# Attention of layer 0 with its keys 13 units behind its rows, and the turn of the rows merged with the router's product

## What was changed

In attention 0 the keys run 13 units behind the rows instead of 11, and the stage has two more steps. The idle matmuls of the lead-in go, and there each head's two row scores are issued together. The values are projected in unit 1 and the maxima turned in unit 3 (they were in units 3 and 1); the four steps of the maxima's split stand behind the first four heads of the next batch; the sums are copied in unit 6 instead of 4, and their Ln and Exp are issued in units 0 and 2 instead of both in unit 0. In both routers one matmul per tile of 128 tokens, by 136 columns (the identity and the router's weights beside it), replaces a transpose and a product by 8 columns; its results are copied three tiles at a time through three banks, 136 wide, and the logits are read from the copy.

```diff
+TURNED = D + 8
...
         AHEAD = 4
-        XT = (3, 7)
+        XT = (3, 6, 7)
+        TURNS = [range(3 * h, min(3 * h + 3, TILES)) for h in range(-(-TILES // 3))]
+        TAKEN = [len(TURNS[n::2]) for n in range(2)]
         A_PST, A_PSO, A_PSM = 3, 6, 7
         A_UNITS = 8 * BATCH
-        A_LAG = 11
         def u_bank(q):
 
             return 4 + (q % 4 if q < 4 * STEPS else q % 2)
 
-        NORM_STEPS = {8 * (b + 3) + 2 if b < BATCH - 2 else 8 * (b + 2) + 6: b for b in range(BATCH)}
-        OUT_STEPS = {8 * (b + 3) + 7 if b < BATCH - 3 else 8 * (b + 3) + 3 if b < BATCH - 2 else 8 * (b + 2) + 7: b
+        NORM_STEPS = {8 * (b + 3) + (4 if b < BATCH - 2 else 0): b for b in range(BATCH)}
+        OUT_STEPS = {8 * (b + 3) + 7 if b < BATCH - 3 else 8 * (b + 3) + (5 if b < BATCH - 2 else 1): b
                      for b in range(BATCH)}
         SPREAD_BY_DMA = BATCH - 2
-        SPREAD_STEPS = {8 * (b + 2) + 5: b for b in range(SPREAD_BY_DMA, BATCH)}
-        INVERT_STEPS = {8 * (b + 3) if b < BATCH - 2 else 8 * (b + 2) + 5: b for b in range(BATCH)}
-        RESIDUAL_STEPS = {8 * (b + 4) + 2 if b < BATCH - 3 else 8 * (b + 3) + (5 if b < BATCH - 2 else 1): b
+        SPREAD_STEPS = {8 * (b + 2) + 7: b for b in range(SPREAD_BY_DMA, BATCH)}
...
             def project_qk(b):
-                if b:
+                if b >= 2:
+                    pe.wait_ge(a_m, b - 1)
+                elif b:
                     pe.wait_ge(a_va, b)
                 pe.wait_ge(ln_out, LNO + 9 + b // BPC)
                 x = N[:, b * SEQ:(b + 1) * SEQ]
@@ -389,10 +399,10 @@
             ln(LN_ATTN, H, lambda k: pe.wait_ge(ln_out, LNO + k + 1), first_batch)
 
             def project_v(b):
-                if b:
-                    pe.wait_ge(a_m, b)
+                if b >= 4:
+                    pe.wait_ge(a_att, b - 3)
                 else:
-                    pe.wait_ge(a_k, 1)
+                    pe.wait_ge(a_k, b + 1)
                 for n in range(2):
                     m = nc.tensor.matmul(PS[:, A_PSM, n * D:(n + 1) * D], N[:, b * SEQ + n * P:b * SEQ + (n + 1) * P],
                                          wqkv[:, 2 * D:3 * D], start=True, stop=True)
@@ -402,10 +412,10 @@
 
 
                 pe.wait_ge(a_sp, b + 1)
-                if b >= 3:
-                    pe.wait_ge(a_att, b - 2)
+                if b + 1 < BATCH:
+                    pe.wait_ge(a_va, b + 2)
                 else:
-                    pe.wait_ge(a_k, b + 2)
+                    pe.wait_ge(a_att, BATCH - 3)
                 for n, block in enumerate((0, 1, 1)):
                     m = nc.tensor.matmul(PS[:, A_PSM, n * P:(n + 1) * P], mxs[:, block, :], identb[:, :],
                                          start=True, stop=True)
@@ -416,7 +426,7 @@
                 if b + 4 < BATCH:
                     pe.wait_ge(a_k, b + 5)
                 elif b == BATCH - 4:
-                    pe.wait_ge(a_va, BATCH)
+                    pe.wait_ge(a_m, BATCH - 1)
                 elif b == BATCH - 3:
                     pe.wait_ge(a_m, BATCH)
                 else:
@@ -496,27 +506,26 @@
                     pe.wait_ge(a_q, 4 * b + u // 2 + 1)
                 if keys_on:
                     minus_maxima(v)
-                if rows_on:
-                    row_scores(t, 0, False)
+                if rows_on and not keys_on:
+                    for n in range(2):
+                        row_scores(t, n, False)
+                        row_scores(t, n, True)
                 if keys_on:
+                    if rows_on:
+                        row_scores(t, 0, False)
                     key_scores(v, False)
-                if rows_on:
-                    row_scores(t, 1, False)
-                    row_scores(t, 0, True)
-                    row_scores(t, 1, True)
-                if keys_on:
+                    if rows_on:
+                        row_scores(t, 1, False)
+                        row_scores(t, 0, True)
+                        row_scores(t, 1, True)
                     key_scores(v, True)
-                if v < 0:
-                    idle(1, A_PSO, SEQ)
-                if t == 0:
-                    idle(2, A_PSO)
                 if v % 2 == 1 and 0 <= v // 2 - 1 < 4 * BATCH:
                     weigh(v // 2 - 1)
                 if t == A_STEPS - 1:
                     idle(3, 0)
-                if u == 1 and 1 <= b <= BATCH:
+                if u == 3 and 1 <= b <= BATCH:
                     transpose_maxima(b - 1)
-                if u == 3 and b < BATCH:
+                if u == 1 and b < BATCH:
                     project_v(b)
                 if u == 5 and b + 1 < BATCH:
...
 
-                def logits(k):
+                def route(k):
 
                     pe.wait_ge(ln_out, LNO + 8 * c["ln"] + k + 1)
-                    for n in range(4):
-                        m = nc.tensor.matmul(PS[:, 6, (4 * k + n) * 8:(4 * k + n + 1) * 8],
-                                             N[:, k * CH + n * P:k * CH + (n + 1) * P], c["rw"][:, :], start=True, stop=True)
-                    if k == NCH - 1:
-                        m.then_inc(q["logits"], 1)
-
-                def turn_rows(k):
-
-                    if k >= 2:
-                        pe.wait_ge(q["xt_odd" if k % 2 else "xt_even"], l * NCH // 2 + k // 2)
-                    for n in range(4):
-                        m = nc.tensor.transpose(PS[:, XT[k % 2], n * P:(n + 1) * P], N[:, k * CH + n * P:k * CH + (n + 1) * P],
-                                                ident[:, :])
-                    m.then_inc(q["xt"], 1)
-
-                def route(k):
-                    logits(k)
-                    turn_rows(k)
+                    for h in turned_by(k):
+                        if h >= 3:
+                            pe.wait_ge(q["xt_even" if h % 2 else "xt_odd"], l * TAKEN[(h - 3) % 2] + (h - 3) // 2 + 1)
+                        for i, t in enumerate(TURNS[h]):
+                            m = nc.tensor.matmul(PS[:, XT[h % 3], i * TURNED:(i + 1) * TURNED], N[:, t * P:(t + 1) * P],
+                                                 turnw[:, l, :], start=True, stop=True)
+                        m.then_inc(q["xt"], 1)
 
                 ln(c["ln"], X, c["ready_pe"], lambda k: route(k - 3) if k >= 3 else None, at=LN_AT3)
-                route(NCH - 3)
-                logits(NCH - 2)
-                logits(NCH - 1)
-                turn_rows(NCH - 2)
-                turn_rows(NCH - 1)
+                for k in range(NCH - 3, NCH):
+                    route(k)
 
                 def shared_in(j):
...
 
-            def invert_sums(b):
+            def log_sums(b):
                 if b < SPREAD_BY_DMA:
                     act.wait_ge(a_moved[b % 2], 64 * (b // 2 + 1))
                 else:
                     act.wait_ge(a_sh, b - SPREAD_BY_DMA + 1)
                 nc.scalar.activation(rec[:, :], rec[:, :], ACT.Ln).then_inc(a_inv, 1)
+
+            def exp_sums(b):
                 act.wait_ge(a_inv, 2 * b + 1)
                 nc.scalar.activation(rec[:, :], rec[:, :], ACT.Exp, scale=-1.0).then_inc(a_inv, 1)
 
@@ -946,11 +943,13 @@
                 b, u, v = t // 8, t % 8, t - A_LAG
                 if 0 <= v < A_UNITS:
                     exps(v)
-                if u == 1 and 1 <= b <= BATCH:
+                if u == 3 and 1 <= b <= BATCH:
                     copy_maxima(b - 1)
-                if t in INVERT_STEPS:
-                    invert_sums(INVERT_STEPS[t])
-                if u == 4 and b >= 2:
+                if t in LOG_STEPS:
+                    log_sums(LOG_STEPS[t])
+                if t in EXP_STEPS:
+                    exp_sums(EXP_STEPS[t])
+                if u == 6 and b >= 2:
                     keep_weighed(b - 2)
                 if u == 5 and b + 1 < BATCH:
...
-                    act.wait_ge(q["xt"], k + 1)
-                    nc.scalar.activation(rows[l][:, 4 * k:4 * k + 4, 0:D], PS[:, XT[1], :].rearrange("p (n d) -> p n d", d=D),
-                                         ACT.Copy).then_inc(q["xt_odd"], 1)
-
-                ln(c["ln"], lambda k: keep_rows(k - 4) if k >= 4 and k % 2 else None, at=LN_AT3, late=True)
-                keep_rows(NCH - 3)
-                keep_rows(NCH - 1)
+                    for h in turned_by(k):
+                        if h % 2:
+                            act.wait_ge(q["xt"], h + 1)
+                            t, n = TURNS[h][0], len(TURNS[h])
+                            nc.scalar.activation(rows[l][:, t:t + n, :],
+                                                 PS[:, XT[h % 3], 0:n * TURNED].rearrange("p (n d) -> p n d", d=TURNED),
+                                                 ACT.Copy).then_inc(q["xt_odd"], 1)
+
+                ln(c["ln"], lambda k: keep_rows(k - 4) if k >= 4 else None, at=LN_AT3, late=True)
+                for k in range(NCH - 4, NCH):
+                    keep_rows(k)
                 if l:
                     act.wait_ge(q["step"], 2)
```

(92 more changed lines are left out.)

## The program it belongs to

```python
h = _layernorm(x) * (1 + ca) + sa
xn = _ln(h, g_attn, b_attn)
qkv = xn @ qkv_w + qkv_b                       # 16 heads of 8
scores = where(causal, -inf, q @ k.T / sqrt(8))
attn = softmax(scores) @ v
attn = attn @ out_w + out_b
...
# layer 0: one of 8 experts per token, and a shared expert
idx = argmax(x_ @ router.T)
y = expert[idx](x_) + shared(x_)
...
# layer 1: one of 8, weighted by its probability
probs = softmax(x @ router_w); top1 = argmax(probs)
y = 2 * probs[top1] * routed[top1](x) + shared(x)
```

## The kernel as it stood

| | us |
|---|---|
| median of 3 runs | 1006.69 (1005.62 to 1007.31) |
| profiled execution | 1006.74 |
| its span | 1005.0 |
| TensorE busy | 931.5 (93%) |
| VectorE busy | 620.7 (62%) |
| ScalarE busy | 554.4 (55%) |
| TensorE's share of the chain that ended last | 81% |
| mean granted clock of TensorE | 0.978 |

### Its profile

How to read it: one execution, slowest core, us unless ns; L and a number is a source line. 1 busy time by engine, 2 the same in 40 slices (tenths; PEclk the granted TensorE clock), 3 DMA queues, 4 the chain that set the end, 5 groups by cost and what they waited for, 6 DMA issues and landing times.

```text
span 1005.0 us, 21539 instructions
## 1 busy us (share of the span) xinstructions
PE 931.5 (93%) x7391; PEld 600.4 (60%) x7391; DVE 620.7 (62%) x2056; ACT 554.4 (55%) x1075; POOL 460.5 (46%) x697
## 2 busy tenths in 40 slices
PE   8999999999989989999996898889997999999997
PEld 3567777777754223334642796456664644499995
DVE  4788888888824975872553454578772653344444
ACT  6536776767667554574521574567875622255551
POOL 1146777776741945640056464345452044323331
PEclk9999999999999998999998899999997999999999
DMA  6720000000001000030011336000000000121115
GB/s 209 245 75 13 9 11 13 12 9 13 13 32 64 0 0 1 0 132 36 1 38 43 86 94 195 8 2 1 3 1 1 1 30 29 36 59 47 51 30 178
DMA packets 38329, 45.82 MB, mean 46 GB/s; under 512 B 7840, under 2 KB 31648, under 8 KB 37360
## 3 DMA queue, kind: packets, MB, share of 16 engines
q1 hardware_dynamic: 33712, 35.13, 11.5%
q0 software_dynamic: 4512, 9.32, 2.8%
HBM read 31.19 MB, written 18.69 MB: 50 GB/s over the span
## 4 chain that ended last, share of the span: by engine, by line
PE 81%; DVE 6%; ACT 6%; issue 3%; DMA 2%; POOL 2%; SPq 0%; DVEq 0%; ACTq 0%; POOLq 0%
PE PS L686 5%; PE PS L703 5%; PE PS L693 5%; PE PS L444 5%; PE PS L486 5%; PE PS L637 4%; PE PS L340 4%; PE PS L639 4%; PE PS L646 4%; PE PS L457 4%; PE PS L349 3%; PE PS L546 2%; PE PS L813 2%; PE PS L437 2%; PE PS L794 2%
## 5 line engine op out<-in xcount | busy, mean ns | idle before, releaser
L922 ACT ACTIVATE pw<-PS 128x384 f32<-128x384 f32 x256 | 111.5, 488 | 70.8 <-PE PS L466 68.2
L1602 POOL TENSOR_SCALAR_AFFINE_SELECT pw<-pw 128x256 f32<-128x256 f32 x256 | 104.6, 432 | 74.5 <-ACT pw L922 72.3
L1200 DVE CUSTOM_DVE_ANT_0 PS<-PS,above 128x256 f32<-128x256 f32 x256 | 115.4, 451 | 31.7 <-PE PS L437 31.3
L1668 POOL DMA_INDIRECT token_rows<-xnb,slot_in x77 | 73.7, 958 | 104.3 <-ACT xnb L1028 104.3
L1654 POOL TENSOR_TENSOR XS<-XS,N 128x512 f32<-128x512 f32 x64 | 81.1, 1284 | 57.1 <-DVE N L1278 34.5
L444 PE MATMUL PS<-kf,qm 32*128 32x256 f32 x512 | 102.6, 426 | 0.5 <-POOL qm L1611 0.5
L1454 DVE TENSOR_TENSOR rsb<-sqb,PS 128x256 f32<-128x256 f32 (+1 forms) x77 | 42.5, 553 | 84.7 <-PE PS L693 84.1
L1202 DVE CUSTOM_DVE_ANT_0 PS<-PS,above 128x128 f32<-128x128 f32 x256 | 84.1, 328 | 0.0
L1624 POOL TENSOR_SCALAR_AFFINE_SELECT pw<-pw 128x256 f32<-128x256 f32 x128 | 55.9, 471 | 59.7 <-ACT pw L1073 59.7
L1611 POOL TENSOR_SCALAR qm<-qs,qmask 128x256 f32<-128x256 f32 x64 | 59.6, 933 | 44.2 <-ACT kf L903 44.2
L1011 ACT ACTIVATE sqb<-PS 128x512 f32<-128x512 f32 x48 | 28.7, 597 | 89.2 <-PE PS L637 89.2
(11 more groups left out here) (214 smaller groups left out, 2383.0 us busy)
## 6 DMA issues: line engine op xcount, KB each, us to landing
sorted_rows<-empty_rows_dram SPq DMA_DIRECT2D x2, 2535.0 KB, 14.9
slot_in<-sorted_rows SPq DMA_DIRECT2D x77, 65.0 KB, 1.9
N<-token_rows SPq DMA_DIRECT2D x16, 256.0 KB, 4.7
X<-xT_dram SPq DMA_DIRECT2D x8, 256.0 KB, 5.8
token_rows<-empty_rows_dram SPq DMA_DIRECT2D x1, 2048.0 KB, 24.8
ATT<-gate_dram SPq DMA_DIRECT2D x1, 2048.0 KB, 7.7
XS<-down_dram SPq DMA_DIRECT2D x1, 2048.0 KB, 13.1
H<-up_dram SPq DMA_DIRECT2D x1, 2048.0 KB, 8.2
```

Source lines behind the costliest of these rows:

```text
L922: nc.scalar.activation(pw[:, w % 2, j + n, :], PS[:, A_PST + (2 * v + n) % 3, 0:3 * P], ACT.Exp).then_inc(a_p, 1)
L1200: nc.vector.tensor_tensor_reduce(x[:, 0:SEQ], x[:, 0:SEQ], above[:, :], 1.0, -3e38, ALU.add, ALU.max, mx[:, t // 8 % 2, 1, j, g:g + 1])
L1602: m = nc.gpsimd.affine_select(x[:, :, SEQ * k:SEQ * k + P], x[:, :, SEQ * k:SEQ * k + P], [[0, 2], [1, P]], ALU.is_ge, 0.0, base=0, channe ...
L1668: nc.gpsimd.indirect_dma_start(token_rows[l][:, :], bass.IndirectOffsetOnAxis(slot_in[:, r, D:D + 1].bitcast(mybir.dt.int32), 0), slot_out ...
```

## A guess before measuring

It took TensorE to bound attention 0's steady part and layer 1's router, VectorE the filler-free lead-in and layer 0's router end. Terms -1.5 - 3 - 2 = -6.5 us gave 1000.2 us, range 995.5 to 1006.5.

## Measured

The edit cost 1.1% of the run time.

The changed kernel takes 1019.15 us (median of 9 runs) against 1007.0 us (10 runs): slower, ratio 1.011, 95% interval 1.0083 to 1.0137. The forecast was 1000.2 us. Three of the nine runs (1032 to 1036 us) were in a slower state of the chip, which the ratio leaves out and the median doesn't. The profiled execution has a span of 1019.6 us against 1005.0 us.

The account below looks back on a forecast made before the run.

Parts of the forecast that it names:

- its sum: Whole kernel: -1.5 us in attention 0's edges, -3 us in layer 1's router, -2 us in layer 0's, together -6.5 us.
- -1.5 us for a lead-in without idle matmuls: Attention 0's edges: eleven units cost 3 us less, two more units of lead-in and tail give back about 1.5 us.
- VectorE's own work would set the pace: Attention 0's lead-in: without filler, heads finished one by one, VectorE's work of about 1.27 us replaces 1.54 us a unit.
- its other side: Lead-in clock falls to half, attention loses 6 us, routers give back only 2 us: 1011 us; slower kernel given 0.10.
- a late Ln: Attention 0, in the slower case only: log of the sums late behind its four copies, within the 6 us loss.
- a short wait for the first exponential: Attention 0's steady batches, 14.8 us each: TensorE's one wait per batch moves from unit 1 to unit 3, not going.
- lead-in and tail: Attention 0's edges: two units longer each, losing overlap of rows and keys, yet -1.5 us net without filler.
- the merged matmuls: Both routers: four tiles as eight instructions of 136 columns; layer 1 gains about 3 us, layer 0 about 2 us.
- The price of a tile: Routers: four merged tiles take 0.95 to 1.3 us, against 0.79 us for logits and 0.49 us for turns per chunk.
- the fall of the clock to 0.53 behind the narrow matmuls: Routers behind the norm: clock stood at 0.53 behind the run of narrow matmuls; about 2.5 us to be saved there.
- layer 1, which was to gain 3 us: Layer 1's router: bound by TensorE, so the merged matmuls were to gain about 3 us.

## Looking back

### Why the prediction was wrong

It forecast 1000.2 us, faster; the kernel took 1019.15 us, slower. Two costs made it so, and neither was in its sum: TensorE's clock fell when the filler (the idle matmuls of the lead-in, whose results nobody reads) was gone, which lengthened the lead-in of attention 0 by 13.9 us, and ScalarE waited in every batch for the transfers of the sums, which cost 7.8 us from batch 1 to batch 15. Without the second the batches gain 6 us, as the run with only the Ln moved shows (200.6 us against 206.6 before).

**The filler.** The sum had -1.5 us for a lead-in without idle matmuls, where VectorE's own work would set the pace. Without them TensorE, waiting for VectorE to free a bank, was idle for 2.05 us to 43.7 us; its granted clock fell there to about half, the 1.2 GHz level, and stood there nearly all the time to 84 us. At that clock the rows, the projections and the first keys of the lead-in set the pace themselves: batch 1's maxima, the mark taken here for the lead-in's end, were copied at 88.11 us instead of 73.81. Taking the filler alone out of the kernel before made it 1017.39 us against 1006.96. Putting it back into the changed kernel brought the copy to 78.80 us and the time to 1014.09 us; with the other cost mended too, it is the step from 1011.5 to 1005.32 us. Both steps are smaller than the 9 us by which the lead-in shrank, and where the rest went is open. So the step of the sum that failed is that VectorE would set the pace at full clock; what the lead-in takes without filler at full clock no run shows. The prediction named this fall as its other side, at 1011 us, and gave a slower kernel a chance of 0.10: the mechanism was right, its chance and its price too small. It had attention 0 lose 6 us, a late Ln included; it lost 16.4, and the clock came back only at 84 us. The Trainium skill, "TensorE: Matmul & The Clock Gate", section "What's actually happening", says that the throttled state is the default and that activity releases it. The trace agrees on what the filler did (1.00 with it, 0.51 from 60 to 84 us without), but not on work alone releasing the clock: in those 24 us TensorE was busy for 21.90 and the clock stayed down.

**The transfers of the sums.** The prediction spoke of a late Ln (the logarithm by which ScalarE inverts the softmax sums) in half a sentence, as a part of its other side, and left it out of its sum. The sums are copied two units later than before, in unit 6, while their Ln kept its place in unit 0 of the next batch. Four transfers, issued some 0.6 us apart and landing 2.0 us (median) behind their issue, don't fit into what is left: by an estimate from those medians they take 3 x 0.6 + 2.0 = 3.8 us, and ScalarE was ready for the Ln 3.2 us behind the copy. That is the 0.6 us of the shortest waits; in the batch with 1.63 us the last transfer landed 3.0 us behind its issue. ScalarE waited 13.8 us for them in 14 waits, the exponentials of the next unit stood behind it in order, and TensorE behind those: its wait for exponentials grew from 8.1 to 18.0 us. Where the wait was 0.62 us the batch still took 14.57 us, where it was 1.63 us it took 15.5. With the Ln one unit later and nothing else changed the kernel fell from 1019.15 to 1011.5 us, and with the filler in it from 1014.09 to 1005.32 us: 7 to 9 us, and TensorE's wait fell to 8.8 and 8.9 us. The Trainium skill, "DMA: Bandwidth & Descriptors", section "Anatomy of one DMA — SWDGE (gpsimd) path", gives about 2.0 us of fixed cost whatever the size, for the path from GpSimd; here SyncE's queue shows the same 2.0 us for 32 KB.

**The steady batches.** The prediction took them for unchanged: the same matmuls, and a short wait for the first exponential that would move from one unit to another and not go. The wait did move and not go: TensorE waits 0.46 us behind the turned maxima in both orders. But where the transfers were in time a batch took 14.36 us against 14.82, about 6 us in all (200.6 against 206.6 us from batch 1 to batch 15), and that the prediction missed. The gain isn't in TensorE's waits for exponentials (8.1 us before, 8.8 and 8.9 with the Ln one unit later) but in its busy time, 13.83 us a batch against 14.30 for the same 227 matmuls. Two units got shorter: the one in which VectorE adds the values' bias (1.89 to 1.71 us) and the one that ends with the turn of the maxima (2.12 to 1.83). In both, before, a head's row scores started late, as VectorE had not yet reduced earlier ones and so not freed their bank. Three of its four steps of the maxima's split then stood in one block, and 0.98 us passed from the first to the next reduction; one at a time behind a head they hold up the next reduction by 0.1 to 0.2 us. The norm's step of 0.77 us, too, no longer stands one unit ahead of the values'. VectorE is busy for 12.12 us a batch instead of 12.85. So the likely cause is that VectorE's extra steps are spread out; this is argued from the traces and was not tried alone. The changed kernel spent this gain, and more, on the late transfers.

**The longer lead-in.** With both costs mended the kernel takes 1005.32 us, and with the routers' part alone on the kernel before it takes 1004.98. The attention's new order is then worth nothing on balance: 6 us gained in the batches, 5.0 us paid from the first row scores to batch 1's maxima (39.1 us against 34.1), some of it for the two units more, and 0.6 us at the end. The prediction had lead-in and tail, two units longer but without filler, gain 1.5 us. How much the order by head and the lag each cost was not tried apart.

**The routers.** The prediction gave the merged matmuls 5 us, most of it as time that TensorE saves; alone they gave 2 (1004.98 against 1006.96 us, at the edge of the noise). The price of a tile was about right (0.23 to 0.26 us, forecast 0.24 to 0.33, before 0.32), and the fall of the clock to 0.53 behind the narrow matmuls is gone (1.00). What failed is the step from TensorE's time to the chain: the logits used to be issued ahead of the last two chunks' turns, and now they come with the rows, through the copy. In layer 0 VectorE's first step on them begins 25.6 us behind the norm's first matmul in both kernels, in layer 1, which was to gain 3 us, 26.3 us instead of 26.7. In layer 0 only the steps behind it are shorter: the experts' table is ready 33.8 us behind that matmul instead of 35.3.

### What to carry to other kernels

A filler matmul may be what keeps the clock: before one is taken out, look at how long TensorE will stand waiting there, and price the whole stretch until the clock is back, not only the work that the filler displaced. When a copy that feeds transfers is moved later, move its reader by as much, and count issue spacing and landing time of all the transfers between them; on ScalarE, which kept the order here, a late reader became a wait for everything behind it. Look, too, whether small steps of an engine that frees banks stand in one block: spread out, they are the likely source of 6 us here. When two products are merged, ask which of their results the critical chain wanted first.

### What was not expected of the hardware

The clock fell towards the end of one pause of 2.05 us (2.3 us where only the filler was taken out), and it was hard to win back by work at half speed. From 60 to 84 us TensorE was busy 21.90 of 24 us, mostly with matmuls that use 32 rows of the array, at 0.51. Ahead of that, some 2 us behind two projections that use all 128 rows (to about 55.7 us), it was granted 1.00 from 58 to 60 us and lost it again. Whether the kind of matmul or the pauses between them made the difference, no run here tells apart.
